# Layer norms with the mean subtracted beside the root, and a second cross attention mixed with the values as weights, on two column halves

### Which function is being tuned?

```python
x = x + L0_attn(_layernorm(x))            # 16 heads of 64
x = x + L0_xattn(_layernorm(x), ctx)      # cosine attention, then ln2, an MLP of 1024
x = x + L0_ffn(_layernorm(x))             # 16 experts, 4 of them kept, and a shared one
x = x + L1_attn(_layernorm(x))            # linear attention, 16 heads of 16
x = x + L1_xattn(_layernorm(x), ctx, mask)
x = x + L1_ffn(_layernorm(x))             # 8 experts, 2 of them kept

def L1_xattn(x, context, mask):           # one k and one v of width 64 for all 16 heads
    xn, cn = layer_norm(x, ln_g, ln_b), layer_norm(context, cln_g, cln_b)
    q = split_heads(xn @ Wq) * scale
    k, v = jnp.split(cn @ Wkv, 2, axis=-1)
    attn = softmax(einsum('bhid,bjd->bhij', q, k) + mask)
    out = merge_heads(einsum('bhij,bjd->bhid', attn, v)) @ Wout
    val, gate = jnp.split(xn @ W1, 2, axis=-1)
    return out + silu(gate) * val @ W2
```

### Which lines change?

In every norm VectorE now subtracts the mean from the first half of the columns while ScalarE takes the root, and multiplies that half once the reciprocal is there. The two turned halves go to two banks. VectorE copies the first half to `xT` and ScalarE the second, each after its own turn, and the matmuls that use `xT` first wait for each half by itself.

In the second cross attention the mix takes `v1` (125 x 64) as weights and streams the turned exponentials (112 columns). The result has the features on the partitions, an even head on partitions 0 to 63 and an odd one on 64 to 127, two heads at a time. The reciprocals of the sums are spread over the partitions by sixteen matmuls, ScalarE copies them to `rb`, and VectorE multiplies while it copies the bank to `oT`. The pass `e_norm` and the turns `e_back` are gone, and all four first tiles of the output projection now go together.

```diff
+        LN_BANKS = {LN_A: (7, 6), LN_B: (0, 3), LN_M: (0, 3), LN_C: (0, 3), LN_D: (0, 2), LN_E: (0, 7), LN_F: (0, 7)}
...
-                def ln_keep(i, bank):
-                    act.wait_ge(s("ln_turned"), i + 1)
-                    A(xT[:, :, :], ps[bank][:, 0:KT * T].rearrange("p (k i) -> p k i", k=KT), ACT.Copy).then_inc(s("ln_kept"), 1)
+                def ln_second_half(i, bank, which=None):
+
+                    act.wait_ge(s("ln_turned"), KT * i + 2)
+                    if which is None:
+                        A(xT[:, 1, :], ps[bank][:, 0:T], ACT.Copy).then_inc(s("ln_half1"), 1)
+                    else:
+                        A(xT[:, 1, :], ps[bank][:, 0:T], ACT.Identity, scale=gb(which, 0, 1), bias=gb(which, 1, 1)).then_inc(s("ln_half1"), 1)
...
-                def e_keep(n):
-                    act.wait_ge(s("e_o_turned"), n + 1)
-                    A(oT[:, 4 * n:4 * n + 4, :], ps[7][:, 0:4 * T].rearrange("p (a b) -> p a b", b=T), ACT.Copy).then_inc(s("e_oT"), 1)
+                def e_keep_sums(n):
+                    act.wait_ge(s("e_spread"), n + 1)
+                    A(rb[:, n], ps[7][:, 0:4 * T].rearrange("p (a b) -> p a b", b=T), ACT.Copy).then_inc(s("e_rb"), 1)
...
                 def ln_norm(i, src):
 
+                    dve.wait_ge(s("ln_var"), i + 1)
+                    c.link(V.tensor_scalar(xn[:, tile(0)], src[:, tile(0)], mv[:, 0:1], None, ALU.subtract))
                     dve.wait_ge(s("ln_std"), i + 1)
                     c.link(V.reciprocal(std[:, 1:2], std[:, 1:2]))
-                    for k in range(KT):
-                        V.tensor_scalar(xn[:, tile(k)], src[:, tile(k)], mv[:, 0:1], std[:, 1:2], ALU.subtract, ALU.mult).then_inc(s("ln_norm"), 1)
...
+                    V.tensor_scalar(xn[:, tile(0)], xn[:, tile(0)], std[:, 1:2], None, ALU.mult).then_inc(s("ln_norm"), 1)
+                    V.tensor_scalar(xn[:, tile(1)], src[:, tile(1)], mv[:, 0:1], std[:, 1:2], ALU.subtract, ALU.mult).then_inc(s("ln_norm"), 1)
+
+                def ln_first_half(i, which=None):
+
+                    bank = LN_BANKS[i][0]
+                    dve.wait_ge(s("ln_turned"), KT * i + 1)
+                    if which is None:
+                        V.tensor_copy(xT[:, 0, :], ps[bank][:, 0:T]).then_inc(s("ln_half0"), 1)
...
-                def e_norm(n):
+                def e_sums(n):
+                    dve.wait_ge(s("e_exp"), 8 * n + 8)
+                    V.reciprocal(rs[:, 8 * n:8 * n + 8], rs[:, 8 * n:8 * n + 8]).then_inc(s("e_recip"), 1)
+
+                def e_keep_o(n):
                     dve.wait_ge(s("e_mixed"), n + 1)
-                    c.link(V.reciprocal(rs[:, 8 * n:8 * n + 8], rs[:, 8 * n:8 * n + 8]))
-                    V.tensor_tensor(qsq[:, 512 * n:512 * n + 512].rearrange("p (h d) -> p h d", d=DH), ps[5 + n][0:T, :].rearrange("p (h d) -> p h d", d=DH),
-                                    rs[:, 8 * n:8 * n + 8].unsqueeze(2).to_broadcast([T, 8, DH]), ALU.mult).then_inc(s("e_norm"), 1)
+                    dve.wait_ge(s("e_rb"), n + 1)
+                    V.tensor_tensor(oT[:, 4 * n:4 * n + 4, :], ps[5 + n][:, 0:4 * T].rearrange("p (a b) -> p a b", b=T), rb[:, n], ALU.mult).then_inc(s("e_oT"), 1)
...
                     if h == 9:
-                        e_norm(0)
-                e_norm(1)
+                        e_sums(0)
+                    if h == 13:
+                        e_keep_o(0)
+                e_sums(1)
+                e_keep_o(1)
...
                     for k in range(KT):
                         pe.wait_ge(s("ln_norm"), KT * i + k + 1)
-                        at = ps[bank][:, k * T:(k + 1) * T] if other is None or k == 0 else ps[other][:, 0:T]
-                        ins = nc.tensor.transpose(at, xn[:, tile(k)], ident[0:T, 0:T])
-                    ins.then_inc(s("ln_turned"), 1)
...
+                        nc.tensor.transpose(ps[LN_BANKS[i][k]][:, 0:T], xn[:, tile(k)], ident[0:T, 0:T]).then_inc(s("ln_turned"), 1)
...
-                def e_mix(h):
-                    pe.wait_ge(s(("e_pT_a", "e_pT_d")[h % 2]), h // 2 + 1)
+                def e_mix(hp):
+                    for half, kept in enumerate(("e_pT_a", "e_pT_d")):
+                        pe.wait_ge(s(kept), hp + 1)
                     for m in range(CH):
-                        ins = mm(ps[5 + h // 8][0:T, (h % 8) * DH:(h % 8 + 1) * DH], p1T[:, h % 4, m, :], v1[:, m, :], m == 0, m == CH - 1)
-                    if h % 8 == 7:
+                        for half in range(2):
+                            ins = mm(ps[5 + hp // 4][half * DH:(half + 1) * DH, (hp % 4) * T:(hp % 4 + 1) * T],
+                                     v1[:, m, :], p1T[:, (2 * hp + half) % 4, m, :], m == 0, m == CH - 1)
+                    if hp % 4 == 3:
                         ins.then_inc(s("e_mixed"), 1)
 
-                def e_back(n):
-                    pe.wait_ge(s("e_norm"), n + 1)
+                def e_spread(n):
+                    pe.wait_ge(s("e_recip"), n + 1)
                     if n:
-                        pe.wait_ge(s("e_oT"), n)
-                    for m in range(4):
-                        ins = nc.tensor.transpose(ps[7][:, m * T:(m + 1) * T], qsq[:, tile(4 * n + m)], ident[0:T, 0:T])
-                    ins.then_inc(s("e_o_turned"), 1)
+                        pe.wait_ge(s("e_rb"), n)
+                    for j in range(8):
+                        h, half = 8 * n + j, j % 2
+                        ins = mm(ps[7][half * DH:(half + 1) * DH, (j // 2) * T:(j // 2 + 1) * T], rs[:, h:h + 1].to_broadcast([T, DH]), ident[0:T, 0:T], True, True)
+                    ins.then_inc(s("e_spread"), 1)
...
                     e_turn(h)
-                    if h:
-                        e_mix(h - 1)
+                    if h % 2 and h > 1:
+                        e_mix(h // 2 - 1)
                     if h == 11:
-                        e_back(0)
-                e_mix(H - 1)
+                        e_spread(0)
+                e_spread(1)
+                e_mix(HP - 1)
                 pe.wait_ge(s("e_oT"), 1)
-                by_tokens(ps[2][0:T, 0:D], oT, "wo1", False, True, range(3))
-                e_back(1)
-                by_tokens(ps[2][0:T, 0:D], oT, "wo1", False, True, range(3, 4))
+                by_tokens(ps[2][0:T, 0:D], oT, "wo1", False, True, range(4))
```

More of the change, by code:

```diff
@@ L148, in build_program @@
         p1, p1T = sb("p1", [T, 4, S2]), sb("p1T", [CP, 4, CH, T])
+        rb = sb("rb", [P, 2, 4, T])
         row = lambda name, n: rows[:, ROWS[name]:ROWS[name] + n]
@@ L234, in _ @@
                 pool.wait_ge(s("cb_loaded"), 16)
-                pool.wait_ge(s("ln_kept"), LN_D + 1)
                 for k in range(KT):
+                    pool.wait_ge(s(f"ln_half{k}"), LN_D + 1)
                     nc.gpsimd.tensor_tensor(qz[:, k], xT[:, k, :].unsqueeze(1).to_broadcast([P, 8, T]),
@@ L252, in ln_sqrt @@
                         A(std[:, 1:2], mv[:, 1:2], ACT.Sqrt, bias=eps[0:T, 0:1]).then_inc(s("ln_std"), 1)
-                def ln_affine(i, which, bank):
-                    act.wait_ge(s("ln_turned"), i + 1)
-                    A(xT[:, 1, :], ps[bank][:, 0:T], ACT.Identity, scale=gb(which, 0, 1), bias=gb(which, 1, 1)).then_inc(s("ln_kept"), 1)
-                def ln_keep(i, bank):
-                    act.wait_ge(s("ln_turned"), i + 1)
-                    A(xT[:, :, :], ps[bank][:, 0:KT * T].rearrange("p (k i) -> p k i", k=KT), ACT.Copy).then_inc(s("ln_kept"), 1)
+                def ln_second_half(i, bank, which=None):
[4 more added lines that the diff above has]
+                        A(xT[:, 1, :], ps[bank][:, 0:T], ACT.Identity, scale=gb(which, 0, 1), bias=gb(which, 1, 1)).then_inc(s("ln_half1"), 1)
                 def split_hi(name):
@@ L271, in _ @@
                 ln_sqrt(LN_A)
-                ln_keep(LN_A, 7)
+                ln_second_half(LN_A, LN_BANKS[LN_A][1])
                 act.wait_ge(s("c_var"), 1)
@@ L323, in _ @@
                 ctx_keep(9)
-                ln_affine(LN_B, LN1, 3)
+                ln_second_half(LN_B, LN_BANKS[LN_B][1], LN1)
                 ctx_keep(10)
@@ L348, in _ @@
                 ln_sqrt(LN_M)
-                ln_affine(LN_M, LN2, 3)
+                ln_second_half(LN_M, LN_BANKS[LN_M][1], LN2)
                 for f in range(FT):
@@ L358, in _ @@
                 ln_sqrt(LN_C)
-                ln_keep(LN_C, 0)
+                ln_second_half(LN_C, LN_BANKS[LN_C][1])
                 act.wait_ge(s("c_logit"), 1)
@@ L371, in _ @@
                 A(v1[:, :, :], ps[5][0:CP, 0:CH * DH].rearrange("p (c d) -> p c d", d=DH), ACT.Copy).then_inc(s("v1_kept"), 1)
-                ln_keep(LN_D, 0)
+                ln_second_half(LN_D, LN_BANKS[LN_D][1])
                 for n in range(2):
@@ L386, in _ @@
                 ln_sqrt(LN_E)
-                ln_affine(LN_E, LNX, 7)
+                ln_second_half(LN_E, LN_BANKS[LN_E][1], LNX)
                 for n in range(2):
@@ L415, in _ @@
                     if h == 11:
```

(73 more changed lines are left out.)

### What does the profiler show before the change?

The page is one execution under the profiler, slowest core; times in us unless marked ns, Lnnn a source line. Parts: engine busy times, 40 slices in busy tenths (PEclk is TensorE's granted clock), DMA queues, the critical chain, the costliest instruction groups (busy, mean ns, idle before and its releaser), DMA issues.

```text
span 234.7 us, 3613 instructions; the slowest of 8 cores (230.7 to 234.7 us)
## 1 busy us (share of the span) xinstructions
PE 221.9 (95%) x1449; PEld 197.4 (84%) x1449; DVE 100.2 (43%) x257; ACT 90.7 (39%) x217; POOL 18.2 (8%) x22
## 2 busy tenths in 40 slices
PE   6599999987999989999999999999989999999994
PEld 6496788855898979999698998999879789999883
DVE  2329997875513046857363332557252100000000
ACT  3117697332333651002311436657337133322130
POOL 6000035071000000000500000000000000000000
PEclk9769889999999999999996798889999999999999
DMA  6999999434203664456970186300054288999200
GB/s 124 317 320 345 272 360 331 187 90 178 91 3 106 244 275 137 179 179 201 303 218 0 20 331 209 158 0 3 0 181 147 54 336 264 264 290 349 89 0 20
DMA packets 7295, 42.10 MB, mean 179 GB/s; under 512 B 936, under 2 KB 1536, under 8 KB 2928
## 3 DMA queue, kind: packets, MB, share of 16 engines
q1 hardware_dynamic: 6992, 41.41, 53.2%
q10 hardware_dynamic: 288, 0.48, 0.7%
HBM read 41.77 MB, written 0.11 MB: 178 GB/s over the span
## 4 chain that ended last, share of the span: by engine, by line
PE 85%; DVE 8%; DMA 3%; ACT 2%; issue 1%; SPq 0%
PE bank L171 71%; DMA ring<-w_qk 3%; PE bank L1034 2%; PE bank L173 2%; PE bank L174 2%; PE bank L175 2%; DVE xn L452 2%; PE bank L778 2%; DVE kz L505 2%; PE bank L750 1%; DVE split_lo L475 1%; PE bank L841 1%; DVE stats L444 1%; DVE cTs_lo L510 0%; ACT std L252 0%
## 5 line engine op out<-in xcount | busy, mean ns | idle before, releaser
L171 PEld LDWEIGHTS bank<-xT,ring 128*128 128x128 f32 x592 | 72.9, 203 | 4.9 <-issue 3.4
L171 PE MATMUL bank<-xT,ring 128*128 128x112 f32 x592 | 73.7, 287 | 3.4 <-DMA ring<-w_qk 2.9
L171 PE MATMUL bank<-ring,hT 128*112 128x256 f32 x196 | 45.1, 383 | 0.0
L171 PEld LDWEIGHTS bank<-ring,hT 128*112 128x112 f32 x196 | 34.0, 179 | 6.8
L431 ACT ACTIVATE hT<-bank,cb_sb 128x112 f32<-128x112 f32 x64 | 17.2, 360 | 30.1 <-PE bank L171 30.1
L735 DVE SCALAR_TENSOR_TENSOR X<-bank,share,X 112x256 f32<-112x256 f32 x8 | 3.9, 484 | 49.6 <-PE bank L171 49.6
L778 PE MATMUL bank<-ident 128*128 128x128 f32 x92 | 14.1, 315 | 1.6 <-POOL ident L214 1.6
L778 PEld LDWEIGHTS bank<-ident 128*128 128x128 f32 x92 | 13.4, 226 | 1.8 <-POOL ident L214 1.6
L686 DVE CUSTOM_DVE_ANT_0 p<-bank,mask_sb 112x375 f32<-112x375 f32 x16 | 8.7, 548 | 10.9 <-PE bank L171 10.9
L171 PE MATMUL bank<-v,p1T 125*112 125x64 f32 x96 | 12.5, 269 | 0.1
L171 PEld LDWEIGHTS bank<-v,p1T 125*112 125x112 f32 x96 | 11.6, 190 | 0.2 <-DVE p1T L705 0.2
(11 more groups left out here) (189 smaller groups left out, 275.9 us busy)
## 6 DMA issues: line engine op xcount, KB each, us to landing
ring<-w_e SPq DMA_DIRECT2D x16, 1024.0 KB, 6.1
ring<-w_gu SPq DMA_DIRECT2D x4, 1024.0 KB, 6.4
ring<-w_f SPq DMA_DIRECT2D x3, 1024.0 KB, 6.5
ring<-w_wq SPq DMA_DIRECT2D x2, 1024.0 KB, 11.3
ring<-w_w SPq DMA_DIRECT2D x2, 1024.0 KB, 15.6
ring<-w_dn SPq DMA_DIRECT2D x4, 512.0 KB, 4.5
ring<-w_qk SPq DMA_DIRECT2D x2, 512.0 KB, 8.3
ring<-w_qk SPq DMA_DIRECT2D x1, 1024.0 KB, 12.1
```

Of the source, the lines that this page charges most:

```text
L171: return nc.tensor.matmul(o, left, right, start=start, stop=stop)
```

### What were the times without the change?

| what | value |
|---|---|
| time, median of 3 runs | 237.5 us |
| the profiled execution, its own time | 236.53 us |
| its span on the slowest core | 234.7 us (the 8 cores: 230.7 to 234.7 us) |
| TensorE busy | 221.9 us, 95% of the span |
| VectorE busy | 100.2 us, 43% |
| ScalarE busy | 90.7 us, 39% |
| share of the chain that ended last | TensorE 85%, VectorE 8%, DMA 3%, ScalarE 2% |
| mean granted TensorE clock of that core | 0.945 of full speed |

### Faster or slower?

New time over old: 0.9852, so faster.

The changed kernel takes 233.84 us (median of 4 runs, 233.37 to 234.14), against 237.87 us for the kernel before (median of 4 runs). One of those four, 241.01 us, was in the slower of the two states that executions of these kernels show, in which cores are granted a lower clock; all medians from here on leave such runs out, which makes the kernel before 237.50 us (3 runs, 237.07 to 238.23). The difference between the medians is then 3.7 us. The ratio is 0.9852, 95% interval 0.9815 to 0.9889: 1.5% faster, or 2.6 to 4.4 us less.

What follows compares the result with a forecast made beforehand. TensorE was taken to bound the kernel where the change acts. Savings of 2.3 us (attention loop), 0.3 (tail) and 1.3 (norms) summed to 3.9 us, giving 233.6 us, range 230.8 to 236.8.

Steps and rivals of the forecast that it cites:

- The overlap: Mix of the second cross attention: two heads' passes in different column halves overlap, a pair costing about 0.56 us, not 1.06.
- ScalarE becomes the limit, with 1.03 us a head: Loop over heads, second cross attention: exponent 0.61, accumulator read 0.19, half a copy of 0.45; 16 heads about 17.3 us.
- The spreading matmuls hide in TensorE's slack: Second cross attention: the sixteen matmuls spreading the reciprocals fit in TensorE time freed by the shorter mix.
- The attention's part, 2.6 us with its tail: Second cross attention: 2.3 us less in the loop over 16 heads, plus about 0.3 us in the tail.
- the 0.3 us forecast for the tail: After the attention loop: reciprocal, 0.69 us product and second-half turns leave the path; output matmuls still queue on TensorE.
- The norms' part, 1.3 us: Norms: 0.5 us at two gates, 0.2 at the MLP norm, 0.1 at the linear attention's; nothing at three others.
- The early subtraction: Plain norm: half of the product moves beside the root, saving about 0.2 us.
- The rival that the halves do not overlap: Second cross attention mix: 96 records at 0.124 us instead of 0.088 add 3.5 us, making 240.4 us; chance of slower 0.10.

### Why was the prediction right in its time and wrong in its parts?

The time was forecast at 233.6 us and came out at 233.84. The main cause of the gain is shown: two heads' mixes run at the same time on two column halves of TensorE. With both heads put in the same half the kernel took 234.86 us where the changed one took 230.60 and the one before 234.57 on the same chip, and a pair's mix took 1.29 us instead of 0.73. The new norms give the other half of the work saved: 1.3 us in the traces, beside 1.34 us from the attention. The forecast of 3.9 us came out right by luck: the attention was overestimated by 1.3 us, and 1.0 us came on top from a term that the forecast did not have. In a later comparison of the same two kernels that term was 1.3 us, and there it goes with the clock of the slowest core.

- **The overlap: right, mis-sized.** A pair's mix was forecast at 0.56 us, six records of 93 ns; it took 0.73. (The 93 ns do not follow from the 0.33 us for two 376-column records that was named as their source: scaled to 112 columns that is 49 ns a record. The pace measured is 96.) In the changed kernel the two halves' records start 6 to 7 ns apart and the next two 96 ns after them, so the overlap itself is complete: six times 96 ns. The missing 0.15 us are the way in and out: the second two records start 147 ns after the first two, and the next score 189 ns after the last. In the kernel with both heads in one half the same two gaps are there (147 and 189 ns), so they do not come from the overlap. They stand where TensorE goes over from full-width matmuls to 64-column ones and back, and there the weight load starts with the matmul (150.57 and 150.58 us) instead of ahead of it. The Trainium skill, "TensorE: Matmul & The Clock Gate", section "Measured speedup vs the span model", takes matmuls packed into different tiles of the array to last as long as one, and about 4 ns more for each further tile; this trace agrees in kind, with starts 6 to 7 ns apart. "TensorEngine Tiling (Array Packing)", section "Key Properties", also in the Trainium skill, says that a change of the tiling mode drains TensorE; the gaps of 147 and 189 ns stand where the mode changes, though no run here tells a drain from another cause.
- **"ScalarE becomes the limit, with 1.03 us a head": wrong.** In the changed kernel two heads take 2.23 us, 1.12 us a head, and TensorE is busy for 8.00 of 8.00 us. Two terms failed. The saving on the mixes was taken at 0.50 us a pair (1.06 less 0.56), and the loop gives 0.28. And ScalarE's 1.03 us was too high: it is busy for 6.20 of 8.00 us, 0.86 us a head, since the read of the accumulator (0.19 us), which the sum counts in full, still runs while the next exponential starts. The kernel before showed that too, with 5.08 us of 8.00 at 1.26 us a head, 0.80 a head.
- **"The spreading matmuls hide in TensorE's slack": wrong.** There was no slack. With 24 of their 32 records left out, the stretch from the loop's first turn to the next norm's statistics fell from 22.84 to 21.68 us. All 32 therefore cost about 1.55 us (an estimate by that rate), against the two times 0.39 us of the turns they replace. They also brought a wait, and there TensorE does wait for ScalarE, which copies the spread sums (0.55 us) ahead of the next exponential.
- **The attention's part, 2.6 us with its tail: too high.** With the attention alone changed, the same stretch is 22.84 us against 24.18 with the old attention at the full clock, 1.34 us, and the kernel took 233.35 us against 234.26. The account: eight pairs at 0.28 us give 2.2 us, the spreading takes 1.55 and gives back 0.78 for the turns, which leaves 1.4. Nothing is left over for the 0.3 us forecast for the tail.
- **The norms' part, 1.3 us: right in sum, not in its terms.** Stage by stage, the traces show 0.36 us at the first gate and 0.45 at the second (0.5 each forecast), 0.1 at the linear attention's norm and 0.1 behind it, nothing at the MLP's (0.2 forecast; it had two banks and two copies already), and 0.33 at the norm of the second cross attention, forecast at nothing, on a core at the full clock (2.85 us with the old norms, 2.52 with the new). There both copies used to wait for the second turned half (both started at 127.13 us, the second turn at 126.78); now the first half is copied after its own turn. The reason given for forecasting nothing, that this norm ends on the matmuls that keep the clock up, holds on cores at the lower level: with the new norms alone all eight were there, and took 2.9 to 3.5 us. Together the terms make 1.3 us. The early subtraction was to bring 0.2 us a norm and brings 0.05 at the gates: it is a third VectorE operation of 0.35 us beside a root of 0.29, and with the old order put back alone a gate norm takes 2.45 us where it takes 2.40 as changed and took 2.76 before.
- **What was not forecast: the clock of the slowest core.** 1.34 and 1.3 us make 2.7 us; the medians say 3.7 us in the first comparison, where the interval of the ratio allows 2.6 to 4.4, and 4.0 in a second one, where it allows 3.2 to 5.2. In that second one, cores with a mean granted clock of 0.983 to 0.987 of full speed span 230.0 us before and 227.3 as changed, 2.7 us less, as the traces say. The rest lies in how many cores fall lower. At 0.974 or less were 26 of 104 cores before, some in each of the 13 runs, and they took 2.4 us longer; of the changed kernel it was 1 of 32, in one run of four. The metric is the slowest core, so the median moves by more than the work. With the attention alone changed such a core was in all 9 runs, with the norms alone in 3 of 5, on a chip where the kernel before had one in 14 of 15. Four runs of the changed kernel are few for such a count, and what keeps the clock up when both parts are changed is not shown. In the first comparison the changed kernel had 26 of its 32 cores at 0.974 or less, and the clocks of the kernel before are on record for one run only, so how much of the 3.7 us is the clock there stays open.
- **The rival that the halves do not overlap** was forecast at 240.4 us, 6.8 over the likely case. With both mixes of a pair in one half it costs 4.3 us over the changed kernel. The spreading matmuls still ran on two halves there; one after the other they would take about 1.5 us more (an estimate: 16 more starts at 95 ns). That makes 5.8 us, so the price was about 1 us too high. It took 0.124 us a record of the mix; the twelve records in one half take 0.107 each (1.29 us).

### What carries over to other kernels?

With a stationary operand of 64 columns, two float32 matmuls whose outputs lie on different halves of the partitions ran together: twelve records that had taken 1.06 us took 0.73, and 1.29 with both outputs on one half. Take about 0.15 us for each group of such matmuls into the sum, so group them, and before calling added matmuls free, look whether the engine has an idle microsecond after the saving. In a chain of short steps an operation moved beside another is worth little if it is itself longer than that other, 0.05 us here; a bank for each half, with the copy that ends the chain split between two engines, was worth 0.31. And where the metric is the slowest of eight cores, compare the cores at like clock before putting a difference of medians down to work.

### What did the runs show of the hardware that was not expected?

- Where TensorE passes from full-width matmuls to 64-column ones, the weight load and the first matmul start together (150.57 and 150.58 us with both heads in one half, both at 151.15 as changed), where before the load of the mix preceded its matmul by about 0.1 us. It costs about 0.15 us for every group, with or without overlap. The spreading matmuls, also of 64 columns, bear it out: those that follow a mix start 95 to 100 ns after each other from the first on, and those that follow full-width turns have a gap of 146 ns behind their first two records.
- In the old mix the pace was not set by the streamed columns alone. A record of 64 streamed columns behind a load of 112 started every 98 ns, and in the new one a record of 112 streamed columns behind a load of 64 every 96 ns.
- The cores of one run, with one program, ended between 224.5 and 229.9 us. About half of that lies behind the norm of the second cross attention, where one core kept a granted clock of 1.00 and the other had 0.67, part of it at the 1.2 GHz level.
- What such a stretch costs can be read beside each other in the traces. From the statistics of that norm to those of the next, a core of the changed kernel with 1.00 from 121 to 131 us took 40.9 us, one with 0.83 took 41.8, and a core with 0.67 took 43.5 in the kernel with the old subtraction, where one with 1.00 took 40.9.
